# Transposing z with VectorE blocks and DMA instead of TensorE, and multiplying it by u on POOL

## Chip, cores and metric

One core of one Trainium2 chip runs the kernel. The metric is device time in microseconds: the median of three runs for the kernel before, beside one profiled execution. Engines are named as in the profile: PE is TensorE, DVE VectorE, ACT ScalarE, POOL GpSimd, and SP the engine whose queue issues every transfer of this kernel.

## The reference

The input is x of 1 x 2048 x 512 in float32. With h = 16 heads of 32 it is, cut to what matters:

```python
xn = layernorm(x)
q = k = elu(heads(xn @ Wqk + bqk))
v = heads(silu(xn @ Wv + bv));  u = silu(xn @ Wu + bu)
kv = einsum('bhnd,bhne->bhde', k, v)           # sums over all 2048 tokens
o = einsum('bhnd,bhde->bhne', q, kv)           # back to 2048 x 512
z = (o - mean(o)) / sqrt(var(o) + eps)
s = (u * (z * ln_g + ln_b)) @ Wo + bo
f = (silu(xn @ w_gate.T) * (xn @ w_up.T)) @ w_down.T   # 2048 hidden units
out = x + s * silu(f)
```

## The kernel before

**Tiles and passes.** The tokens lie in four tiles of 512. Pass 0 (p = 0) handles tiles 0 and 1 together, pass 1 tiles 2 and 3. A pass runs two k groups, two u groups, and then eight chunks c of 256 hidden units: a group gate(p, c), a group up(p, c), and the down projection of the chunk before. The sum kv is complete only in pass 1, so the rest of the attention branch for all four tiles (s = 0 to 3) is spread over the chunks of pass 1.

**Groups.** A group is a 2x2 block product done with seven block products instead of eight (`run_group`). Each block product is two 128-row steps of three matmuls (high x high, low x high, high x low parts, float32r, 128x512 each), so 42 matmuls. VectorE and ScalarE drain the banks and form the four blocks: ScalarE's `snapshot`, then `u_sums`, `c22`, `c21`, `c12` on VectorE. The seventh product of a group (weights S4) needs the group's `c22` to be done. The down projection is also done by seven (`project_down_by_seven`), in two halves g_ = 0 and 1 of 21 matmuls; its operands are three h sums that POOL and VectorE form (`h_sums`) and split in high and low parts.

**A chunk of pass 1 on TensorE.** Group gate(1, c); first half of the down projection of chunk c-1; first three products of up(1, c); second half of the down projection; then, in the odd chunks, `attend(c // 2)`, which writes o of a tile to banks 4 to 7, tokens across the partitions, and in the even chunks 2, 4 and 6 `transpose_z(c // 2 - 1)`: sixteen 128x128 transposes of z into the same banks, features across the partitions; then the other four products of up(1, c). A chunk takes 31.3 us.

**The attention branch.** In chunk c odd VectorE takes the statistics of o (`ln_scale_of`) and POOL the power -0.5 (`power`). In the next, even chunk, VectorE normalises o from the banks into `half_of(rb, 0)` (`z_blocks`), two blocks ahead of `c22` of the gate group and two behind it; the first half of the down projection waits for that, as it needs the banks. TensorE transposes z at the end of that chunk. ScalarE applies ln_g and ln_b from the banks into `half_of(rb, 1)` (`zgs`). VectorE multiplies by u in `half_of(ra, 1)` (`y_products`), just ahead of the blocks of up(1, c) (`up_blocks`). SP stores y of tiles 0 to 2 to `y_dram` and loads the next u. Tile 3 has its turn after the last chunk, ahead of which stands `project_out(0)`.

**Who is in order.** Each engine runs its program in the order written; waits are on semaphores. POOL's work in pass 1 is small: `power` in the odd chunks, `h_sums` at the end of each chunk (four sums and splits of h for the next), and after the last chunk the four low halves of Wo (`wo_split`), for which `project_out(0)` waits step by step, the low parts of y of tile 1, and the last additions. SP issues per chunk the operand loads of the next groups (`load_ops`), the two parts of wd (`load_wd_second` for the second half, `load_wd` for the next chunk's first), and the loads and stores of q, u, y.

Of the kernel before, what the change touches and what calls it, by code (L numbers as in the profile page):

```python
# [12 lines left out]
P = 128  # L13
TILE = 512
# [21 lines left out]
def build(nc, x, xT, w_in, w_down, w_v, w_o, bqk, bu, bo, ln_g, ln_b, bv, outT):  # L36
# [13 lines left out]
    with ctx:  # L50
# [9 lines left out]
        q_dram = scratch("q_dram", (NT, P, NK, TILE))  # L60
        u_dram = scratch("u_dram", (NT, P, NK, TILE))
# [129 lines left out]
        zt_ready = sem("zt_ready")  # L191
        zg_done = sem("zg_done")
# [199 lines left out]
        def _(sp):  # L392
# [117 lines left out]

            def store_rows(i):
# [35 lines left out]
            for p in range(2):  # L547
# [14 lines left out]
                for c in range(NCP):  # L562
# [26 lines left out]
                    if p == 1 and c >= 1:  # L589
                        load_wd_second(c - 1)  # L590
                        load_wd(c)
                    if p == 0 and c == 1:

                        sp.wait_ge(kv_added, 1 + 2)
                        for j in range(2):
                            sp.wait_ge(q_stored[j], 16)
                        load_x_spread(2)
                        load_x_spread(3)
                        for j in range(2):
                            sp.dma_start(half_of(ra, j), xT[:, :, (2 + j) * TILE:(3 + j) * TILE]).then_inc(xt_ready[j], 16)  # L600
                    if p == 1 and c == 0:
# [6 lines left out]
                    s = c // 2  # L608
                    if p == 1 and c % 2 == 0 and 2 <= c <= 6:

                        sp.wait_ge(o_ready, NB * s)
                        sp.dma_start(half_of(ra, 0), q_dram[s]).then_inc(q_loaded, 16)
                    if p == 1 and c == 4:
                        sp.wait_ge(w_split, splits(v_ring(1), 5))
                        sp.dma_start(raw[:, :, :], w_o).then_inc(wo_loaded, 16)
                    if p == 1 and c == 1:
                        sp.dma_start(half_of(ra, 1), u_dram[0]).then_inc(u_loaded, 16)
                    if p == 1 and c % 2 == 1 and c >= 3:

                        sp.wait_ge(y_stored, 16 * s)  # L620
                        sp.dma_start(half_of(ra, 1), u_dram[s]).then_inc(u_loaded, 16)
                    if p == 1 and c == 3:
                        sp.dma_start(raw_down[:, :, :], y_dram[0][:, 0:2, :]).then_inc(y_loaded[0], 16)
                        sp.dma_start(wsum[:, :, :].rearrange("p a n -> p (a n)"),
                                     y_dram[0][:, 2:4, :].rearrange("p a n -> p (a n)")).then_inc(y_loaded[0], 16)
                    if p == 1 and c < NCP - 1:
                        load_ops(up(p, c + 1))
                    if p == 1 and c % 2 == 0 and 2 <= c <= 6:

                        sp.wait_ge(y_done, NK * s)  # L630
                        sp.dma_start(y_dram[s - 1], half_of(ra, 1)).then_inc(y_stored, 16)
# [18 lines left out]
            sp.wait_ge(zt_ready, NK * NT)  # L650
# [15 lines left out]
        def _(pool):  # L666
# [89 lines left out]

            def token_sum_fourth():

                b21 = two(ra, 1)
                pool.wait_ge(t_sum_dve, 6)  # L760
                pool.tensor_tensor(two(rb, T4), b21, two(rb, T2), ALU.subtract).then_inc(t_sum_pool, 1)
# [50 lines left out]
            for c in range(NCP):  # L812
                if c % 2 == 1:
                    power(NT + c // 2)
                if c < NCP - 1:
                    h_sums(NCP + c)
# [16 lines left out]
        def _(act):  # L833
# [244 lines left out]
            def zgs(s):  # L1078
                if s >= 1:
                    act.wait_ge(y_done, NK * s)  # L1080
                for m in range(NK):
                    act.wait_ge(zt_ready, NK * s + m + 1)
                    act.activation(half_of(rb, 1)[:, m, :], bank[4 + m][:, :], ACT.Identity,
                                   bias=cols[:, LNB, m:m + 1], scale=cols[:, LNG, m:m + 1]).then_inc(zg_done, 1)
# [17 lines left out]
            for p in range(2):  # L1102
# [32 lines left out]
                for c in range(1, NCP):  # L1135
# [19 lines left out]
                    if p == 1 and c % 2 == 0:  # L1155
# [17 lines left out]
        def _(dve):  # L1173
# [339 lines left out]
            def z_blocks(s, blocks):  # L1513
                if s >= 1:
                    dve.wait_ge(zt_ready, NK * s)
# [3 lines left out]
                z_apply(NT + s, o_block, half_of(rb, 0), blocks)  # L1519

# [24 lines left out]
            for p in range(2):  # L1545
# [28 lines left out]
                for c in range(1, NCP):  # L1574
# [26 lines left out]
                    if p == 1 and c % 2 == 0:  # L1601
                        y_products(c // 2 - 1)
# [31 lines left out]
        def _(pe):  # L1634
# [168 lines left out]
            def project_down_by_seven(C, g_):  # L1803
# [10 lines left out]
                for n, (b, op, ho) in enumerate(steps):  # L1814
# [6 lines left out]
                    if g_ == 0 and n < 4 and c >= 1:  # L1821
# [4 lines left out]
                        elif c >= 2:  # L1826
                            pe.wait_ge(zg_done, NK * (c // 2 - 1) + b + 1)
# [73 lines left out]
            for p in range(2):  # L1901
# [15 lines left out]
                for c in range(1, NCP):  # L1917
# [7 lines left out]
                    def rest_of_down():  # L1925
# [3 lines left out]
                        else:  # L1929
                            transpose_z(c // 2 - 1, C - 1)  # L1930
# [52 lines left out]
```

## Time and profile before

| | us |
|---|---|
| median of 3 runs | 692.27 (691.77 to 693.53) |
| profiled execution | 692.08 |
| its span | 690.3 |
| PE busy | 680.4 |
| DVE busy | 489.8 |
| POOL busy | 333.5 |
| ACT busy | 277.6 |

The span runs from the first to the last instruction of the profile. Busy shares are means over the whole span; POOL works mostly in pass 0. The line PEclk gives the clock that TensorE was granted in each of 40 slices, in tenths.

### The profile page before, as it was taken

To read this page: it belongs to the slowest core of one execution; us is meant where nothing else is said; L and a number is where in the kernel's file an instruction comes from. 1 tells how busy PE (TensorE), PEld (TensorE's weight loads), DVE (VectorE), ACT (ScalarE), POOL (GpSimd) and SP (SyncE) were. 2 spreads that over 40 slices of the span, in tenths; PEclk is the share of its full clock that TensorE was granted. 3 is DMA by queue.
4 is the path that set the end of the run, shared out by engine and by line. 5 is a ranking of instruction groups with operands and counts; after the bars stand their busy time and mean duration, and the time that the engine had idled before them with its cause. 6 is when DMAs were issued, how large, how long until landed. Compare 5 with 4: busy or idle time off the path is not lost.

```text
span 690.3 us, 10369 instructions
## 1 busy us (share of the span) xinstructions
PE 680.4 (99%) x3624; PEld 563.6 (82%) x3624; DVE 489.8 (71%) x751; ACT 277.6 (40%) x477; POOL 333.5 (48%) x310
## 2 busy tenths in 40 slices
PE   8999999999999999999999999999999999999997
PEld 7778788888887788888888878888888888888886
DVE  6795365667579568778554366878797788969884
ACT  4578744345243434345455422225042313341340
POOL 4568679696778959782000004224050404134542
PEclk9999999999999999999999999999999999999999
DMA  6159987997848667460688865649595965724683
GB/s 233 57 208 349 355 290 259 310 397 268 306 134 295 233 227 270 176 221 33 214 305 290 295 231 161 232 149 359 155 318 174 373 213 177 259 78 147 250 315 143
DMA packets 99027, 163.25 MB, mean 236 GB/s; under 512 B 9888, under 2 KB 47008, under 8 KB 96160
## 3 DMA queue, kind: packets, MB, share of 16 engines
q1 hardware_dynamic: 98976, 162.58, 67.7%
q8 instruction: 30, 0.49, 0.3%
q14 instruction: 21, 0.17, 0.1%
HBM read 94.12 MB, written 68.43 MB: 235 GB/s over the span
## 4 chain that ended last, share of the span: by engine, by line
PE 89%; DVE 8%; issue 2%; DMA 1%; ACT 1%; SPq 0%; POOL 0%; DVEq 0%; ACTq 0%; POOLq 0%
PE bank L1637 28%; PE bank L1639 28%; PE bank L1638 28%; PE bank L1841 2%; PE bank L1850 1%; PE bank L1771 1%; PE bank L1760 1%; DMA raw<-in_w_v 1%; DVE stats L1176 1%; DVE f L1508 1%; DVE hb L1351 1%; DVE hb L1410 1%; DVE xt_lo L1276 1%; DVE ra L1228 0%; DVE xt_lo L1531 0%
## 5 line engine op out<-in xcount | busy, mean ns | idle before, releaser
L1637 PE MATMUL bank<-xt_hi,wop_hi 128*128 128x512 f32 x352 | 138.0, 392 | 1.3 <-DVE u L1334 1.1
L1639 PE MATMUL bank<-xt_hi,wop_lo 128*128 128x512 f32 x352 | 137.0, 389 | 0.0
L1638 PE MATMUL bank<-xt_lo,wop_hi 128*128 128x512 f32 x352 | 137.0, 389 | 0.0
L1637 PE MATMUL bank<-xb_hi,wop_hi 128*128 128x512 f32 x272 | 106.6, 392 | 0.0
L1639 PE MATMUL bank<-xb_hi,wop_lo 128*128 128x512 f32 x272 | 105.9, 389 | 0.0
L1638 PE MATMUL bank<-xb_lo,wop_hi 128*128 128x512 f32 x272 | 105.9, 389 | 0.0
L741 POOL TENSOR_TENSOR hb<-hb 128x512 f32<-128x512 f32 x7 | 11.3, 1615 | 179.5 <-DVE hb L1433 179.5
L1063 ACT ACTIVATE h_hi<-hb 128x512 fp32r<-128x512 f32 x57 | 34.3, 631 | 126.1 <-DVE hb L1410 125.2
L1637 PEld LDWEIGHTS bank<-xt_hi,wop_hi 128*128 128x128 f32 x352 | 66.1, 188 | 16.3 <-DVE u L1334 2.3
L1637 PE MATMUL bank<-h_hi,wd 128*128 128x512 f32 x200 | 78.2, 391 | 0.1
L1638 PE MATMUL bank<-h_lo,wd 128*128 128x512 f32 x200 | 77.8, 389 | 0.0
L1639 PE MATMUL bank<-h_hi,wd 128*128 128x512 f32 x200 | 77.8, 389 | 0.0
L1639 PEld LDWEIGHTS bank<-xt_hi,wop_lo 128*128 128x128 f32 x352 | 66.1, 188 | 13.8
L1638 PEld LDWEIGHTS bank<-xt_lo,wop_hi 128*128 128x128 f32 x352 | 66.1, 188 | 13.3
L1351 DVE TENSOR_TENSOR g<-bank,u 128x512 f32<-128x512 f32 x54 | 36.9, 688 | 38.4 <-PE bank L1639 37.0
L1508 DVE TENSOR_TENSOR f<-f,bank 128x512 f32<-128x512 f32 x64 | 43.7, 684 | 28.1 <-PE bank L1639 28.0
L1490 DVE TENSOR_TENSOR f<-f,bank 128x512 f32<-128x512 f32 x90 | 58.6, 684 | 4.5
L1637 PEld LDWEIGHTS bank<-xb_hi,wop_hi 128*128 128x128 f32 x272 | 51.1, 188 | 11.0 <-DVE g L1351 0.5
L1639 PEld LDWEIGHTS bank<-xb_hi,wop_lo 128*128 128x128 f32 x272 | 51.0, 188 | 10.7
L1638 PEld LDWEIGHTS bank<-xb_lo,wop_hi 128*128 128x128 f32 x272 | 51.1, 188 | 10.3
L1329 DVE TENSOR_TENSOR u<-bank,u 128x512 f32<-128x512 f32 x40 | 27.5, 686 | 44.3 <-PE bank L1639 36.8
L695 POOL TENSOR_TENSOR wop_lo<-wsum,wop_hi 128x512 fp32r<-128x512 f32 x40 | 53.7, 1364 | 0.0
(158 smaller groups left out, 1265.6 us busy)
## 6 DMA issues: line engine op xcount, KB each, us to landing
ops_dram<-wop_hi SPq DMA_DIRECT2D x60, 256.0 KB, 4.5
ops_dram<-wop_lo SPq DMA_DIRECT2D x60, 256.0 KB, 4.5
wop_hi<-ops_dram SPq DMA_DIRECT2D x60, 256.0 KB, 3.4
wop_lo<-ops_dram SPq DMA_DIRECT2D x60, 256.0 KB, 4.4
raw<-in_w_in SPq DMA_DIRECT2D x20, 512.0 KB, 4.1
wd<-seven_dram SPq DMA_DIRECT2D x7, 896.0 KB, 6.1
raw_down<-in_w_down SPq DMA_DIRECT2D x8, 512.0 KB, 5.5
q_dram<-rb SPq DMA_DIRECT2D x4, 1024.0 KB, 6.6
```

The costliest lines, as they stand in the source:

```text
L695: pool.tensor_tensor(wop(wop_lo, gamma, op, ops), src, f32(wop(wop_hi, gamma, op, ops)), ALU.subtract)\
L741: pool.tensor_tensor(h_sum(T3), b22, b12, ALU.subtract).then_inc(ht_sum, 1)
L1063: act.activation(h_hi[:, i, :], hb[:, i, :], ACT.Copy).then_inc(h_rounded, 1)
L1176: dve.bn_stats(stats[:, n % 2, b, :], source).then_inc(ln_stats, 1)
L1329: dve.tensor_tensor(u2[:, :], bank[BB][:, :], u2[:, :], ALU.add).then_inc(u2_done, 1)
L1351: return dve.tensor_tensor(dst, bank[psum][:, :], u[:, :], ALU.add)
L1490: dve.tensor_tensor(dst, dst, bank[4 + b][:, :], ALU.add).then_inc(f_added, 1)
L1508: dve.tensor_tensor(f[:, n, :], f[:, n, :], source, ALU.add).then_inc(f_added, 1)
L1637: pe.matmul(out, w[0], a[0], start=first, stop=False, skip_group_check=onto)
L1638: pe.matmul(out, w[0], a[1], start=False, stop=False, skip_group_check=onto)
L1639: return pe.matmul(out, w[1], a[0], start=False, stop=last, skip_group_check=onto)
L1841: last = pe.matmul(bank[4 + b][:, m * P:(m + 1) * P], half_of(ra, 0)[:, m, b * P:(b + 1) * P], kvblk[:, m, :], start=True, stop=True)
```

## The change

For tiles 0 to 2 (s = 0 to 2) TensorE no longer transposes z. Tile 3 is left as it was.

- **VectorE, even chunks:** `z_turn(s)` stands where `y_products(s)` stood. It is four transposes, each of one 128x512 block of z in 32x32 pieces, from `half_of(rb, 0)` into `raw`.
- **SP:** at the end of the even chunk `raw` is stored to a new scratch tensor (`turn_store`, 1 MB), where the y store stood. In the next, odd chunk, between the second part of wd and the next chunk's wd, four loads of 32 partitions each (`turn_load`, 256 KB each) bring the pieces to their place in `half_of(rb, 0)`. The y store moves to the end of the odd chunk, the loads of u for tiles 1 and 2 and the load of y of tile 0 one chunk back, the load of Wo from chunk 4 to the end of chunk 6, behind the last z store. The load of u of tile 3 follows the last y store, after the chunks.
- **ScalarE:** `zgs(s)` moves one chunk back, waits for the loads and reads SBUF instead of the banks.
- **POOL, odd chunks 3, 5, 7:** a new `y_products(s)`, four 128x512 multiplications by u, between `power` and `h_sums` (in chunk 7, between `power` and the low halves of Wo).
- **TensorE:** 48 transposes fall away, with the waits of the down projection for `zg_done`. `z_blocks(s)` now waits for `zg_done` instead.

```diff
+            def turn_store(n, region, stored):
+                sp.dma_start(turn_dram[n].rearrange("g p x -> p g x"), region).then_inc(stored, 16)
+
+            def turn_load(n, region, loaded):
+                for g_ in range(P // DH):
+                    own = slice(g_ * DH, (g_ + 1) * DH)
+                    sp.dma_start(region[own, :, :], turn_dram[n][g_].rearrange("(g p) x -> p g x", p=DH)).then_inc(loaded, 16)
...
                     if p == 1 and c >= 1:
                         load_wd_second(c - 1)
+                    if p == 1 and c % 2 == 1 and c >= 3:
+
+                        sp.wait_ge(z_turn_stored, 16 * (c // 2))
+                        turn_load(NT + c // 2 - 1, half_of(rb, 0), z_turn_loaded)
+                    if p == 1 and c >= 1:
                         load_wd(c)
...
                     if p == 1 and c % 2 == 0 and 2 <= c <= 6:
+                        sp.wait_ge(z_turned, NB * (c // 2))
+                        turn_store(NT + c // 2 - 1, raw[:, :, :], z_turn_stored)
+                    if p == 1 and c == 6:
+                        sp.wait_ge(z_turn_stored, 16 * (NT - 1))
                         sp.dma_start(raw[:, :, :], w_o).then_inc(wo_loaded, 16)
...
                     if p == 1 and c % 2 == 1 and c >= 3:
 
-                        sp.wait_ge(y_stored, 16 * s)
-                        sp.dma_start(half_of(ra, 1), u_dram[s]).then_inc(u_loaded, 16)
...
+                        sp.wait_ge(y_done, NK * (c // 2))
+                        sp.dma_start(y_dram[c // 2 - 1], half_of(ra, 1)).then_inc(y_stored, 16)
+            sp.wait_ge(y_stored, 16 * (NT - 1))
+            sp.dma_start(half_of(ra, 1), u_dram[NT - 1]).then_inc(u_loaded, 16)
...
+            def y_products(s):
+                pool.wait_ge(u_loaded, 16 * (s + 1))
+                for m in range(NK):
+                    pool.wait_ge(zg_done, NK * s + m + 1)
+                    pool.tensor_tensor(half_of(ra, 1)[:, m, :], half_of(ra, 1)[:, m, :], half_of(rb, 1)[:, m, :], ALU.mult)\
+                        .then_inc(y_done, 1)
...
                 if c % 2 == 1:
                     power(NT + c // 2)
+                if c % 2 == 1 and c >= 3:
+                    y_products(c // 2 - 1)
                 if c < NCP - 1:
                     h_sums(NCP + c)
...
-                    act.wait_ge(zt_ready, NK * s + m + 1)
-                    act.activation(half_of(rb, 1)[:, m, :], bank[4 + m][:, :], ACT.Identity,
+                    if s < NT - 1:
+                        source = half_of(rb, 0)[:, :, m * P:(m + 1) * P].rearrange("p g (b n) -> p g b n", b=NB)
+                        out = half_of(rb, 1)[:, m, :].rearrange("p (b g n) -> p g b n", b=NB, n=DH)
...
-                    if p == 1 and c % 2 == 0:
+                    if p == 1 and c % 2 == 1 and c >= 3:
                         zgs(c // 2 - 1)
...
+            def z_turn(s):
+                dve.wait_ge(z_normal, NB * (s + 1))
+                if s == 0:
+                    dve.wait_ge(w_split, splits(v_ring(1), 5))
+                else:
+                    dve.wait_ge(z_turn_stored, 16 * s)
+                for b in range(NB):
+                    dve.transpose(raw[:, :, :].rearrange("p g (m b n) -> p g m b n", m=NK, b=NB)[:, :, :, b, :],
+                                  half_of(rb, 0)[:, b, :].rearrange("p (m g n) -> p g m n", m=NK, n=DH)).then_inc(z_turned, 1)
...
                     if p == 1 and c % 2 == 0:
-                        y_products(c // 2 - 1)
+                        z_turn(c // 2 - 1)
...
                         if c % 2 == 1:
                             attend(c // 2, C - 1)
-                        else:
-                            transpose_z(c // 2 - 1, C - 1)
```

## Rows read from the trace of the kernel before

**Rows 1.** The page: busy time and share of the span; granted clock by slice.
```profile
PE 680.4 (99%) x3624; PEld 563.6 (82%) x3624; DVE 489.8 (71%) x751; ACT 277.6 (40%) x477; POOL 333.5 (48%) x310
...
PEclk9999999999999999999999999999999999999999
```

**Rows 2.** Timeline of PE around the output projection: start, duration, engine, line, operation.
```profile
629.52 0.39 PE L1637 MATMUL bank<-xt_hi,wop_hi 128*128 128x512 f32 x1
...
640.17 0.39 PE L1639 MATMUL bank<-xt_hi,wop_lo 128*128 128x512 f32 x1
640.70 0.47 PE L1637 MATMUL bank<-h_hi,wd 128*128 128x512 f32 x1
```

**Rows 3.** Timeline, chunk 3 into chunk 4, of POOL, DVE and PE.
```profile
500.02 1.01 POOL L670 TENSOR_TENSOR rstd<-veps,half 128x4 f32<-128x4 f32 x1 [15.32 <-DVE veps L1185]
...
503.35 0.68 DVE L1414 TENSOR_TENSOR h_lo<-hb,h_hi 128x512 fp32r<-128x512 f32 x1
...
504.55 0.68 DVE L1414 TENSOR_TENSOR h_lo<-hb,h_hi 128x512 fp32r<-128x512 f32 x1
...
511.84 1.52 DVE L1199 TENSOR_SCALAR rb<-bank,moments,rstd 128x512 f32<-128x512 f32 x2
...
513.51 0.47 PE L1637 MATMUL bank<-h_hi,wd 128*128 128x512 f32 x1
```

**Rows 4.** Timeline, chunk 6 into chunk 7, of PE, DVE and POOL.
```profile
590.14 1.91 PE L1850 MATMUL bank<-ident,rb 128*128 128x128 f32 x16
...
592.35 0.39 PE L1639 MATMUL bank<-xt_hi,wop_lo 128*128 128x512 f32 x1
...
591.71 2.63 DVE L1525 TENSOR_TENSOR ra<-ra,rb 128x512 f32<-128x512 f32 x4 [0.60 <-ACT rb L1083]
594.26 0.68 DVE L1351 TENSOR_TENSOR hb<-bank,u 128x512 f32<-128x512 f32 x1
...
595.98 0.39 PE L1637 MATMUL bank<-xb_hi,wop_hi 128*128 128x512 f32 x1
...
609.05 1.30 POOL L755 TENSOR_TENSOR t<-hb,t 128x512 fp32r<-128x512 f32 x1 [0.74 <-ACT t L907]
...
610.94 0.39 PE L1637 MATMUL bank<-t,wd 128*128 128x512 f32 x1
```

**Rows 5.** Groups by line and shape: busy us, mean ns of one, idle before.
```profile
L755 POOL TENSOR_TENSOR xb_lo<-hb,xb_hi 128x512 fp32r<-128x512 f32 x14 | 17.9, 1299 | 0.0
...
L1487 DVE COPY f<-bank 128x512 f32<-128x512 f32 x8 | 5.1, 684 | 0.0
...
L1276 DVE TENSOR_TENSOR xt_lo<-rb,xt_hi 128x1024 fp32r<-128x1024 f32 x8 | 10.2, 1270 | 0.0
...
L1083 ACT ACTIVATE rb<-bank,cols 128x512 f32<-128x512 f32 x16 | 11.1, 778 | 26.6 <-PE bank L1850 26.6
```

**Rows 6.** Timeline of POOL and DVE in chunk 7, after power.
```profile
626.60 6.67 POOL L819 TENSOR_TENSOR wop_lo<-raw,wop_hi 128x512 fp32r<-128x512 f32 x4
...
629.23 1.18 DVE L1531 TENSOR_TENSOR xt_lo<-wsum,xt_hi 128x512 fp32r<-128x512 f32 x1
...
632.04 2.38 DVE L1410 TENSOR_TENSOR hb<-hb,g 128x512 f32<-128x512 f32 x2
```

**Rows 7.** Timeline of SP and ACT, and transfers by line: size, us to landing.
```profile
485.00 3.06 SPq L461 DMA_DIRECT2D wd<-seven_dram  x6
...
501.70 1.17 ACT L1063 ACTIVATE h_hi<-hb 128x512 fp32r<-128x512 f32 x2 [13.53 <-DVE hb L1410]
...
598.37 0.43 SPq L631 DMA_DIRECT2D y_dram<-ra  x1
...
y_dram<-ra SPq DMA_DIRECT2D x3, 1024.0 KB, 8.7
```

**Rows 8.** Timeline of POOL and PE ahead of the second output projection.
```profile
646.35 5.06 POOL L823 TENSOR_TENSOR xb_lo<-raw,xb_hi 128x512 fp32r<-128x512 f32 x4 [13.07 <-ACT xb_hi L1100]
...
653.34 0.48 PE L1637 MATMUL bank<-xb_hi,wop_hi 128*128 128x512 f32 x1
```

More of the change, by code:

```diff
@@ L60, in build @@
         q_dram = scratch("q_dram", (NT, P, NK, TILE))
+        turn_dram = scratch("turn_dram", (2 * NT, P // DH, P, TILE))
         u_dram = scratch("u_dram", (NT, P, NK, TILE))
@@ L191, in build @@
         zt_ready = sem("zt_ready")
+        z_turned = sem("z_turned")
+        z_turn_stored = sem("z_turn_stored")
+        z_turn_loaded = sem("z_turn_loaded")
         zg_done = sem("zg_done")
@@ L509, in store_u, with turn_store_k, turn_load_k @@
                       .then_inc(u_stored[g_], 16)
+            def turn_store(n, region, stored):
[4 more added lines that the diff above has]
+                    sp.dma_start(region[own, :, :], turn_dram[n][g_].rearrange("(g p) x -> p g x", p=DH)).then_inc(loaded, 16)
+            def turn_store_k(t):
+                sp.wait_ge(k_turned, NK * (t + 1))
+                turn_store(t, knat_home(t), k_turn_stored)
+            def turn_load_k(t):
+                sp.wait_ge(k_turn_stored, 16 * (t + 1))
+                turn_load(t, knat_home(t), k_turn_loaded[t])
             def store_rows(i):
@@ L600, in _ @@
                             sp.dma_start(half_of(ra, j), xT[:, :, (2 + j) * TILE:(3 + j) * TILE]).then_inc(xt_ready[j], 16)
+                    if p == 1 and c % 2 == 0 and 2 <= c <= 6:
+                        sp.wait_ge(o_ready, NB * (c // 2))
+                        sp.dma_start(half_of(ra, 0), q_dram[c // 2]).then_inc(q_loaded, 16)
+                    if p == 1 and c == 1:
+                        sp.dma_start(half_of(ra, 1), u_dram[0]).then_inc(u_loaded, 16)
+                    if p == 1 and c in (4, 6):
+                        sp.wait_ge(y_stored, 16 * (c // 2 - 1))
+                        sp.dma_start(half_of(ra, 1), u_dram[c // 2 - 1]).then_inc(u_loaded, 16)
+                    if p == 1 and c == 4:
+                        sp.dma_start(raw_down[:, :, :], y_dram[0][:, 0:2, :]).then_inc(y_loaded[0], 16)
+                        sp.dma_start(wsum[:, :, :].rearrange("p a n -> p (a n)"),
+                                     y_dram[0][:, 2:4, :].rearrange("p a n -> p (a n)")).then_inc(y_loaded[0], 16)
+                    if p == 1 and c < NCP - 1:
+                        load_ops(up(p, c + 1))
                     if p == 1 and c == 0:
@@ L649, in _ @@
                 store_out(0, m, out_done_pool, m + 1)
-            sp.wait_ge(zt_ready, NK * NT)
+            sp.wait_ge(zt_ready, NK)
             sp.dma_start(gate_of(1), g_dram[1]).then_inc(g_loaded[1], 16)
@@ L1080, in zgs @@
                     act.wait_ge(y_done, NK * s)
+                if s < NT - 1:
+                    act.wait_ge(z_turn_loaded, 16 * (P // DH) * (s + 1))
                 for m in range(NK):
-                    act.wait_ge(zt_ready, NK * s + m + 1)
-                    act.activation(half_of(rb, 1)[:, m, :], bank[4 + m][:, :], ACT.Identity,
+                    if s < NT - 1:
+                        source = half_of(rb, 0)[:, :, m * P:(m + 1) * P].rearrange("p g (b n) -> p g b n", b=NB)
+                        out = half_of(rb, 1)[:, m, :].rearrange("p (b g n) -> p g b n", b=NB, n=DH)
+                    else:
+                        act.wait_ge(zt_ready, m + 1)
+                        source, out = bank[4 + m][:, :], half_of(rb, 1)[:, m, :]
+                    act.activation(out, source, ACT.Identity,
                                    bias=cols[:, LNB, m:m + 1], scale=cols[:, LNG, m:m + 1]).then_inc(zg_done, 1)
@@ L1514, in z_blocks @@
                 if s >= 1:
-                    dve.wait_ge(zt_ready, NK * s)
+                    dve.wait_ge(zg_done, NK * s)
                 else:
@@ L1519, in z_blocks @@
                 z_apply(NT + s, o_block, half_of(rb, 0), blocks)
+            def z_turn(s):
+                dve.wait_ge(z_normal, NB * (s + 1))
+                if s == 0:
+                    dve.wait_ge(w_split, splits(v_ring(1), 5))
+                else:
+                    dve.wait_ge(z_turn_stored, 16 * s)
+                for b in range(NB):
+                    dve.transpose(raw[:, :, :].rearrange("p g (m b n) -> p g m b n", m=NK, b=NB)[:, :, :, b, :],
+                                  half_of(rb, 0)[:, b, :].rearrange("p (m g n) -> p g m n", m=NK, n=DH)).then_inc(z_turned, 1)
             def y_products(s):
@@ L1825, in project_down_by_seven @@
                             pe.wait_ge(z_normal, NB * ((c - 1) // 2 + 1))
-                        elif c >= 2:
-                            pe.wait_ge(zg_done, NK * (c // 2 - 1) + b + 1)
                     elif g_ == 1 and n < 4:
```

16 lines of the change are left out of this document (removed).

## The prediction

> **What bounds the kernel now.** I read the page first: TensorE is busy for 680.4 of 690.3 us, at a granted clock of nine tenths or more in every slice; VectorE has 71%, POOL 48%, ScalarE 40% [rows 1]. So a microsecond taken from TensorE's stream is a microsecond gained, and one during which TensorE waits is lost; nothing else counts. The timeline of TensorE gives the pace: 47 steps between 629.52 and 640.17, so 0.2266 us for each 128x512 matmul [rows 2]. Then I read VectorE and POOL in the second pass, where the change sits, because the averages hide how full single stretches are: from 503.35 to 514 VectorE has no idle time [rows 3].
>
> **What is removed.** The 16 transposes of a tile start at 590.14, and the third matmul behind them at 592.35 [rows 4]. Without them that third one would start at 590.14 + 2 x 0.227 = 590.59. Each tile gives 1.76 us, three tiles 5.28 us. I count the whole of it, since TensorE does not wait in this stretch. The fourth tile keeps its transposes.
>
> **Even chunks (2, 4, 6): four VectorE transposes in place of four products.** The old products began at 591.71 and took 2.63 us, after waiting for ScalarE; then the first block sum came at 594.26 [rows 4]. The new transposes wait for nothing and start when the adds into f end, at 591.71 less the 0.60 of waiting, 591.1. The trace shows no transpose. Nearest is a copy of one source of the same 512 elements, 0.68 us [rows 5], and such operations follow each other every 0.60 us (the third of a row starts at 504.55, the first at 503.35) [rows 3]; a pass over twice the elements takes 1.27 [rows 5]. I take 0.60, as the same number of elements is streamed; the bounds are 0.60 and 1.27. The block sum then starts at 591.02 + 2.4 = 593.4, which is 0.85 earlier than before, while TensorE has become 1.76 earlier: VectorE has lost 0.9 against it. TensorE's seventh product of the group started at 595.98 and will be due at 594.22; the sum ends at 594.1, just in time. The last link behind is POOL's fourth split of the h sums, which ended at 610.35 for a product at 610.94 [rows 4], a slack of 0.59. It becomes a stall of 0.3 us, three times: +0.9. With transposes of 1.27 VectorE is 2.7 later still and the stall 3.0, or +9 in all.
>
> The Trainium skill (Vector Engine (DVE) Microarchitecture Reference, The reshape front-end and per-opcode configuration) says that the transpose path is pipelined to one element per cycle and lane. By it the transposes cost what the copy costs and the sum stays; by the double-length row it would be 8 us more. No row shows which.
>
> **Odd chunks (3, 5, 7): four products on POOL.** Alone, such an operation takes POOL 1.30 us [rows 5]. Between 626.60 and 633.27 POOL ran four in 6.67 us, 1.67 each, while VectorE's operations with both inputs in SBUF took 1.18, and a pair 2.38, against 0.68 [rows 3, 6]. Set side by side, each such VectorE operation ends 0.6 us after a POOL operation ends: they take turns, and who comes second waits for the other's end.
>
> The Trainium skill (GPSIMD Engine Reference, Key points) says that POOL and VectorE share their SBUF interfaces and contend when VectorE has two SBUF inputs. Where the products are put, that rule speaks against the change; the numbers of its cost come from the rows.
>
> I play that through in chunk 3. POOL's power ends at 501.03 [rows 3]. VectorE has one operation of the kind ahead of the products, so these run 501.5 to 502.7 and 502.7 to 503.95. VectorE's split at 503.35 waits to 503.95; POOL's third product waits to 504.55 and ends 505.8; VectorE's next waits for it, POOL's fourth runs 506.4 to 507.65, and the third in VectorE's row of three waits for that. The row of three, which ended at 505.2, ends at 508.3: 3.1 us late. Behind it VectorE has no gap, down to the normalised z at 513.36, for which TensorE's matmul of 513.51 already waits now [rows 3]. So TensorE gets 3.05 us in chunk 4, and again in chunk 6 for chunk 5: +6.1. POOL's own h sums, which wait for VectorE, start as late, but TensorE is then late by the same. Bounds: 0, if POOL does all the waiting; 4 x 1.25 = 5 per chunk, if VectorE waits for all four.
>
> **Chunk 7 and the output projection.** There POOL's next work is not an h sum but the four low halves of Wo, which now start at 626.60, directly behind power [rows 6]. The output projection starts at 629.52 with a product that needs the first of them [rows 2]. The four products come ahead: 626.60 + 6.67 = 633.27, one turn of VectorE (its second product of the pair, 0.5), and 1.25 for the first low half: 635.0. TensorE stands from 629.52 to 635.0, 5.5 us. The three others need 1.9 each with turns, and a step of the projection takes 2.72, so they keep ahead. The 0.30 between 640.17 and 640.70 (less one pace), a wait for z, falls away. Net +5.2; without contention 5 x 1.28 from 626.60 gives 633.0, net +3.2.
>
> **Queues.** On SP the store of the last y now waits for POOL, and the loads of u, g and two y's wait behind it: products done 633.3, a store of 1 MB lands 8.7 later by the median of three that had other transfers beside them [rows 7], then four loads. POOL's splits of the second y ended at 651.41 for a projection at 653.34 [rows 8]. By my count the chain ends 5 to 8 us later and TensorE 5.2 later, with 1.9 of room: nothing at the low end, about 1 at the high end; I take 0. The z load adds four DMAs of 256 KB behind the second part of wd, whose last issue ends at 488.06; SP is then idle, so nothing of its queue is moved. With four issues of 0.4 and a landing of 8.7 it is there by 498.4, and ScalarE's four scalings of 0.78 end at 501.5, against its next rounding at 501.70 [rows 5, 7]: just hidden; each microsecond more is one for which ScalarE, and VectorE's splits behind it, stand. The z store goes where the y store stood, and the y store moves to the odd chunks, behind POOL's products, with the next operand loads behind it; those have a whole group of products before they are used. Wo's load now waits for the last z store, issued at 598.37 in the y store's place [rows 7], so it lands 2 x 8.7 later, 616, or some 5 us sooner if the queue is empty; behind it on ScalarE stands the snapshot that VectorE's sums of the last group need. I estimate 0 to 2 us from that and take 0.
>
> **Sum.** -5.3 + 0.9 + 6.1 + 5.2 = +6.9 us. The profiled execution took 692.08 (span 690.3), so 699.0; the median is 0.19 above it, so 699.2.
>
> **Rivals.**
> Forecast, own range 696.5 to 702: 0.50.
> The clock falls in the stall: TensorE stands 5.5 us in one piece, and nothing here stood so long, so the clock of [rows 1] proves nothing for it. If it resumes at 1.2 GHz, the 12 matmuls of the first step take 2.7 us more: 702. Chance 0.15. The Trainium skill (TensorE: Matmul & The Clock Gate, Part 1) says that an idle engine is throttled and must work before the clock comes back.
> POOL's products cost VectorE nothing, as POOL does the waiting: -5.3 + 0.9 + 5.2 = +0.8, 693.1. For it: the turns depend on who comes first. Against: all of VectorE's operations in [rows 6] waited. Chance 0.15.
> Faster: the low halves of Wo are ready in time and the chunks lose nothing, which leaves -5.3 + 0.9, 687.9. It decides at 629.52: five POOL operations must fit in the 2.9 us from 626.60, 0.58 each, or the products stand elsewhere. Chance 0.07, for an order or a wait that I misread.
> Dearer transposes, or z loads that land after ScalarE needs them: 6.9 + 8 by the double-length row, 707. For it: neither has a row. Chance 0.13.
>
> **Numbers.** A measurement of this kernel tells 0.3%, 2.1 us, from no change. Faster: 0.07. Within: most of the 693.1 case, 0.13. Slower: 0.80. The range leaves out 687.9 and 707 and keeps the rest: 693.0 to 704.5.
>
> **What would show it.** TensorE: no transposes but 16, a gap near 5 us ahead of the output projection released by POOL's low halves, gaps that add to 3 us at the end of the gate groups of chunks 4 and 6, released by VectorE, and 0.3 in the odd ones. VectorE: transposes of 0.68, and splits of 1.2 to 1.8 us in chunks 3 and 5. POOL: twelve products of 1.3 to 1.7. I am wrong if POOL's products leave VectorE's durations at 0.68, if transposes last over 1 us, or if ScalarE waits for the z load past 501.

## The result: 712.6 us, 2.8% slower

The changed kernel takes 712.63 us in the median of four runs (711.28 to 713.94), against 692.75 for the kernel before on the same chip: ratio 1.0284, 95% interval 1.027 to 1.0299. The profiled execution took 713.94 us with a span of 712.2. The forecast was 699.2, with a range to 704.5: the sign was right, and the loss three times as large as the 6.9 us worked out. Two of the executions used below, one of 1383.11 us (products_on_vector) and one of 852.05 us (the kernel before beside it), were in a slow state and are left out of every ratio.

The page of the changed kernel, against [rows 1]: TensorE's busy time rose by 5 us though it runs 48 operations fewer, and the granted clock dips in two places.

```profile
PE 685.3 (96%) x3576; PEld 562.4 (79%) x3576; DVE 498.1 (70%) x751; ACT 278.1 (39%) x477; POOL 351.9 (49%) x322
...
PEclk9999999999999999999999999999999899998999
```

What TensorE waited for, over the whole span of the changed kernel (releaser, total us, times, longest). There are two waits of more than 5 us. The second is the one forecast; the first had been costed at nothing.

```profile
PE bank L1692 <- DMA wd<-seven_dram: 6.3, 2, 5.1
PE bank L1692 <- POOL wop_lo L857: 5.3, 1, 5.3
PE bank L1826 <- issue: 3.2, 2, 2.0
PE bank L1692 <- DVE g L1396: 2.0, 2, 1.0
PE bank L1692 <- DVE u L1379: 1.9, 4, 0.6
```

The timeline of TensorE at the two, the first in chunk 5 and the second at the output projection, which answers to [rows 2]. Up to each stall a matmul starts every 0.227 us; behind it one every 0.43.

```profile
556.21 0.39 PE L1694 MATMUL bank<-xt_hi,wop_lo 128*128 128x512 f32 x1
561.67 0.80 PE L1692 MATMUL bank<-h_hi,wd 128*128 128x512 f32 x1 [5.07 <-DMA wd<-seven_dram]
562.26 0.63 PE L1693 MATMUL bank<-h_lo,wd 128*128 128x512 f32 x1
...
643.60 0.39 PE L1694 MATMUL bank<-xb_hi,wop_lo 128*128 128x512 f32 x1
649.26 0.80 PE L1692 MATMUL bank<-xt_hi,wop_hi 128*128 128x512 f32 x1 [5.27 <-POOL wop_lo L857]
649.85 0.63 PE L1693 MATMUL bank<-xt_lo,wop_hi 128*128 128x512 f32 x1
```

The windows of the changed kernel around the first stall (busy us by engine, then granted clock, DMA share, GB/s): 0.50 is the level of 1.2 GHz, and the DMA engines were full, at a share above 1, while TensorE waited.

```profile
556.00:560.00 4.00, 0.60 (x3) 0.17 (x1) 0.76 (x2) 0.00 (x0) 0.00 (x0) 0.87 1.15 321
560.00:564.00 4.00, 2.33 (x6) 1.87 (x7) 0.64 (x1) 0.00 (x0) 0.00 (x0) 0.50 1.12 168
```

I then set the start of every group of products of the second pass beside the same group in the kernel before. The steps in that lateness give this account, next to the terms forecast:

```
                                               forecast   measured
start, before the change begins to act            0         +3.4
three times 16 transposes gone                   -5.3       -5.0
even chunks                                      +0.9       +1.2
odd chunks 3 and 5                               +6.1       +5.5
output projection, the stall itself              +5.2       +5.1
second half of wd late, chunk 5                   0         +5.2
queue, chunk 7 (wd, then Wo's chain)              0         +2.1
matmuls at 1.2 GHz behind the two stalls          0         +4.4
sum (spans 690.3 and 712.2)                      +6.9      +21.9
```

So the queue cost 7.3. In chunk 7 TensorE lost 1.5 ahead of the second half of wd and then 0.6 ahead of `attend`, where it waited for VectorE. Of the 4.4, 1.9 come in chunk 5 and 2.5 in the output projection.

The operations themselves, by line (ns: min, median, max; then first and last start), against the 1299, 684 and 778 ns of [rows 5]. The transposes last 670 ns; four take 2.48 from 604.49, so 0.60 each.

```profile
L790 POOL TENSOR_TENSOR ra<-ra,rb x12: 1289/1738/1757, 503.2 to 645.8; 128x512 f32<-128x512 f32 x12
...
L1573 DVE STREAM_TRANSPOSE raw<-rb x12: 668/670/705, 468.8 to 606.3; 128x512 f32<-128x512 f32 x12
...
L1128 ACT ACTIVATE rb<-rb,cols x12: 798/800/814, 498.5 to 637.8; 128x512 f32<-128x512 f32 x12
```

Timeline of chunk 3 of the changed kernel, DVE and then POOL; it answers to [rows 3].

```profile
505.52 1.21 DVE L1459 TENSOR_TENSOR h_lo<-hb,h_hi 128x512 fp32r<-128x512 f32 x1
506.65 1.78 DVE L1455 TENSOR_TENSOR hb<-hb,g 128x512 f32<-128x512 f32 x1
508.35 1.78 DVE L1459 TENSOR_TENSOR h_lo<-hb,h_hi 128x512 fp32r<-128x512 f32 x1
510.05 0.68 DVE L1396 TENSOR_TENSOR hb<-bank,u 128x512 f32<-128x512 f32 x1
...
503.17 6.42 POOL L790 TENSOR_TENSOR ra<-ra,rb 128x512 f32<-128x512 f32 x4
```

While POOL's four products run, from 503.17 to 509.6, VectorE's operations with two inputs in SBUF take 1.2 to 1.8 us; the one that reads a bank of PSUM keeps its 0.68.

Timeline of POOL in chunk 7, against [rows 6]: the products take the place of the low halves of Wo, which come 6.5 us later.

```profile
640.94 6.59 POOL L790 TENSOR_TENSOR ra<-ra,rb 128x512 f32<-128x512 f32 x4
647.49 5.09 POOL L857 TENSOR_TENSOR wop_lo<-raw,wop_hi 128x512 fp32r<-128x512 f32 x3
```

Timeline of SP's issues around the end of chunk 4, in the kernel before and then in the changed kernel, with chunk 7 of the changed kernel behind them; it answers to [rows 7]. This view holds the part that I had missed.

```profile
528.00 0.94 SPq L612 DMA_DIRECT2D ra<-q_dram  x1
528.99 0.43 SPq L615 DMA_DIRECT2D raw<-in_w_o  x1
...
535.49 0.85 SPq L631 DMA_DIRECT2D y_dram<-ra  x1
...
546.89 5.00 SPq L461 DMA_DIRECT2D wd<-seven_dram  x8
```

```profile
532.90 0.97 SPq L629 DMA_DIRECT2D ra<-q_dram  x1
533.92 0.89 SPq L635 DMA_DIRECT2D ra<-u_dram  x1
534.86 0.73 SPq L637 DMA_DIRECT2D raw_down<-y_dram  x1
535.63 0.43 SPq L638 DMA_DIRECT2D wsum<-y_dram  x1
...
542.68 0.89 SPq L516 DMA_DIRECT2D turn_dram<-raw  x1
...
550.49 7.17 SPq L465 DMA_DIRECT2D wd<-seven_dram  x8
557.71 1.98 SPq L521 DMA_DIRECT2D rb<-turn_dram  x4
...
610.18 1.69 SPq L516 DMA_DIRECT2D turn_dram<-raw  x1
622.32 0.34 SPq L654 DMA_DIRECT2D raw<-in_w_o  x1
622.70 4.03 SPq L465 DMA_DIRECT2D wd<-seven_dram  x8
```

Ahead of the second half of wd that chunk 5 needs stand now q, u, y of the first tile and the z store, 4 MB, besides the weights; before, they were q, Wo and the store of y, 3 MB. TensorE's first product waits for the fourth of the eight loads. Before, the eight issues took 5.00 us from 546.89, the fourth load landed at 552.81, and the product started at 552.86 with no more than 0.04 lost: it was just in time already. Now the issues took 7.17, and the fourth load landed at 561.6:

```profile
552.05 9.57 DMA wd<-seven_dram
```

In chunk 7 SP stood for 10.4 us, to 622.32, for the landing of the z store, because Wo is loaded into the buffer that the store reads, and the second half of wd was queued behind Wo. That is the wait of 1.5. A second chain leaves the same store and ends later. This is the critical path there, the chain that ended last (start, us, what):

```profile
610.18 12.12 DMA turn_dram<-raw
622.32 5.06 DMA raw<-in_w_o
...
629.07 0.49 ACT u L967
629.59 0.70 DVE u L1374
...
634.72 3.82 PE bank L1894 x32
```

ScalarE rounds Wo ahead of its snapshot (u, L967), VectorE's sums wait for the snapshot, and `attend` (L1894) waits for the banks that they empty. By this path the 2.1 us of chunk 7 belong to this chain as a whole, and the 1.5 for wd lie inside it; z_transfers_tiny below bears that out in part.

### The profile page after: what moved, and what is told of

Same layout as the page of the kernel before. It is cut to its first block, busy times and chain, and to the rows that moved or that the text cites. A ratio compares the mean times of both kernels' runs of the same rounds, so it can differ in the third digit from the quotient of the medians.

```text
span 712.2 us, 10297 instructions
## 1 busy us (share of the span) xinstructions
PE 685.3 (96%) x3576; PEld 562.4 (79%) x3576; DVE 498.1 (70%) x751; ACT 278.1 (39%) x477; POOL 351.9 (49%) x322
## 4 chain that ended last, share of the span: by engine, by line
PE 78%; DVE 10%; DMA 5%; issue 3%; POOL 3%; ACT 1%; SPq 0%; DVEq 0%; POOLq 0%
PE bank L1692 25%; PE bank L1693 24%; PE bank L1694 24%; PE bank L1894 2%; DMA turn_dram<-raw 2%; DMA wd<-seven_dram 1%; DVE hb L1455 1%; PE bank L1815 1%; DVE f L1535 1%; POOL ra L790 1%; DVE hb L1396 1%; DVE h_lo L1459 1%; PE bank L1826 1%; DMA raw<-in_w_v 1%; DVE stats L1221 1%
## 5 line engine op out<-in xcount | busy, mean ns | idle before, releaser
L1692 PE MATMUL bank<-xt_hi,wop_hi 128*128 128x512 f32 x352 | 139.8, 397 | 8.3 <-POOL wop_lo L857 5.3
```

The source lines that it names most:

```text
L1692: pe.matmul(out, w[0], a[0], start=first, stop=False, skip_group_check=onto)
```

## Experiments

Four runs that undo one thing each; all are the changed kernel with one thing altered.

**y loaded later.** The load of y of the first tile leaves chunk 4.

```
-                    if p == 1 and c == 4:
+                    if p == 1 and c == 5:
                         sp.dma_start(raw_down[:, :, :], y_dram[0][:, 0:2, :]).then_inc(y_loaded[0], 16)
```

> The changed kernel with one edit: the 1 MB load of y of tile 0 moves from chunk 4 to chunk 5. Theory (a backlog in the queue): in chunk 4 more than 9 MB stand ahead of or beside the second half of wd, about 1 MB more than before, so it lands late and TensorE stands 5.1 us, then runs 1.9 us longer at the lower clock. With 1 MB less the second half lands about 2.5 us sooner by the rate of 390 GB/s, so the stall falls to 2 or 3 us and the clock may hold: 3 to 7 us off 712.6, so 706 to 710. Rival (the z store itself, in 2 KB pieces across four regions, holds the queue whatever stands beside it): no change in that stall, 712.

Measured: 706.66 us (704.86 to 711.22), ratio to before 1.0202 (1.016 to 1.0244), so 6 us less than the changed kernel. The lateness gained at the second half of wd in chunk 5 fell from 5.2 to 1.9 us, and no slow matmuls follow that wait; the odd chunks (2.7 each) stayed, and so did the output projection (7.0 against 7.6). By these two profiles the megabyte ahead of wd was worth 3.3 us and, with it, the clock. The size is loose: wo_low_first and products_on_vector below keep all of these loads, and lost 3.6 and 3.4 us there in their profiles, not 5.2. So it is 1.5 to 3.3; the 6 us of the medians, clock included, speak for the upper end.

```profile
PE bank L1692 <- POOL wop_lo L857: 5.3, 1, 5.3
PE bank L1692 <- DMA wd<-seven_dram: 2.3, 2, 1.7
```

**POOL's products made thin.** POOL multiplies one column in 512; waits and transfers stay.

```
-  pool.tensor_tensor(half_of(ra, 1)[:, m, :], half_of(ra, 1)[:, m, :], half_of(rb, 1)[:, m, :], ALU.mult)
+  pool.tensor_tensor(half_of(ra, 1)[:, m, 0:1], half_of(ra, 1)[:, m, 0:1], half_of(rb, 1)[:, m, 0:1], ALU.mult)
```

> The changed kernel with POOL's twelve multiplications cut to one column of 512, so most of z never reaches y; every wait stays. Theory (POOL and VectorE take turns at SBUF, and the low halves of Wo stand behind the products): the 2.7 us lost in each of chunks 3 to 4 and 5 to 6 vanish, and the 5.4 us in front of the output projection with the 2.2 us of lower clock behind it as well, so 13 us off 712.6: 699.6, with VectorE's splits back at 0.68. Rival (VectorE falls behind in those chunks because the adds and statistics reach it later, not because of POOL): only the output projection gains, 705.

Measured: 698.21 us (695.99 to 702.37), ratio 1.0065 (1.0036 to 1.0095), 14.4 less. Lateness in the odd chunks: 0.0; at the output projection: 0.6. The wait for wd in chunk 5 stayed (4.8 us), and so did the clock fall behind it (2.5 us) and 2.0 of the 2.1 in chunk 7. The first fence is its TensorE at that wait, the second its VectorE in chunk 3: the same lines that took 1.2 to 1.8 take 0.69.

```profile
555.76 0.80 PE L1692 MATMUL bank<-h_hi,wd 128*128 128x512 f32 x1 [4.73 <-DMA wd<-seven_dram]
556.36 0.63 PE L1693 MATMUL bank<-h_lo,wd 128*128 128x512 f32 x1
```

```profile
502.73 0.69 DVE L1459 TENSOR_TENSOR h_lo<-hb,h_hi 128x512 fp32r<-128x512 f32 x1
503.32 0.69 DVE L1455 TENSOR_TENSOR hb<-hb,g 128x512 f32<-128x512 f32 x1
503.93 0.69 DVE L1459 TENSOR_TENSOR h_lo<-hb,h_hi 128x512 fp32r<-128x512 f32 x1
```

So the two POOL terms are separate from the queue term: here they go and it stays, and in y0_load_later they stay and it shrinks.

**Low halves of Wo first.** In chunk 7 POOL makes the last four products behind the four low halves.

```
-                if c % 2 == 1 and c >= 3:
+                if c in (3, 5):
                     y_products(c // 2 - 1)
...
+            y_products(2)
```

> The changed kernel with one edit: POOL forms the four low halves of Wo ahead of the last four products, not behind them. Theory: the 5.4 us in front of the output projection and the 2.2 us of lower clock behind it go, 7.5 us off 712.6: 705, unless the last y, now later by 6 us, with the four loads that stand behind its store, holds the second output projection; then up to 4 us come back there: 705 to 709. Rival (the low halves would be late anyway, since Wo arrives late from behind the z store): 710 or more.

Measured: 713.55 us (713.25 to 714.95), ratio 1.0295 (1.0273 to 1.0317): no gain, a miss. The time is the rival's (710 or more), but not by its reason: the low halves came in time, and the stall ahead of the output projection went. In its place 4.2 us appeared at the last products with wd and 4.0 at the second projection, with 1.5 and 2.6 more at 1.2 GHz behind them:

```profile
PE bank L1693 <- DVE rb L1245: 4.3, 1, 4.3
PE bank L1693 <- POOL xb_lo L862: 3.7, 1, 3.7
```

Behind the low halves the four products still take 6.83 us beside VectorE, whose operations on the way to z took up to 1.78, so z came late; and the last y was stored later, so the load that the splits of the second y wait for landed later. The products were on the path at both places.

**No traffic for z.** Each store and load that turns z moves 64 elements of a row; all waits stay.

```
-  sp.dma_start(turn_dram[n].rearrange("g p x -> p g x"), region)
+  sp.dma_start(turn_dram[n][0:1, :, 0:64].rearrange("g p x -> p g x"), region[:, 0:1, 0:64])
...
-  sp.dma_start(region[own, :, :], turn_dram[n][g_].rearrange("(g p) x -> p g x", p=DH))
+  sp.dma_start(region[own, 0, 0:64], turn_dram[n][0][own, 0:64])
```

> The changed kernel with the z stores and z loads cut to 64 elements a row of one region, so 6 MB of transfers are left out and z is wrong; every wait stays. Theory (backlog): the wd stall of chunk 5 goes with its clock, 7 us, and since Wo no longer waits 12 us for a store, the 1.4 and 0.7 us of chunk 7 go too: 9 us off 712.6, 703.5. Rival (the order on SP's queue alone does it, not the volume): under 2 us off, 711.

Measured: 703.67 us (701.71 to 705.61), ratio 1.0149 (1.012 to 1.0177). The wait for wd cost 1.6 us in chunk 5, with no slow matmuls behind it; the output projection cost its 7.2. So the megabyte of the z store ahead of wd is worth 1.8 us (against wo_low_first and products_on_vector) to 3.6 (against the changed kernel), much like the megabyte of y. In chunk 7 the wait for wd went, but 1.0 us stayed, most of it ahead of `attend`: the z store, 32 KB by this edit, still took 9.5 us to land, against 12.1 for the megabyte, and Wo and the snapshot followed it on the critical path as before.

Next come four kernels that place the work elsewhere. In all of them POOL makes its products in chunks 4 and 6, where it has room, and in chunk 7 ahead of power, so that their stores and the next loads of u move too; y of the first tile is loaded later, and Wo when the buffer is free. The "two tiles" kernels leave the third tile's transposes on TensorE; the "split" kernels make two transposes at once and two behind a later sum.

```
-                if c % 2 == 1 and c >= 3:
-                    y_products(c // 2 - 1)
+                if c in (4, 6, 7):
+                    y_products({4: 0, 6: 1, 7: 2}[c])
```

> The changed kernel with its products and transfers placed elsewhere: POOL multiplies tiles 0 and 1 in chunks 4 and 6, behind its h sums, where VectorE works on the banks, and tile 2 in chunk 7 ahead of power; the y stores and u loads follow that, the load of y of tile 0 goes to chunk 5, and Wo is loaded in chunk 7 behind the last z load and rounded behind the z scalings. Theory (each loss of the changed kernel came from where the work stood, only 0.4 us per even chunk from VectorE's transposes themselves): against the kernel before 3 x 1.67 gained, 3 x 0.4 lost, 0 to 2 us in chunk 7, so 2 to 4 us faster: 689 to 691 beside 693.0. Rival (6 MB of z transfers and the extra work cost wherever they stand): 696 or more.

> As the kernel with three tiles moved, but only tiles 0 and 1 go by VectorE and DMA; tile 2 keeps its transposes on TensorE in chunk 6, ScalarE scales it there, and Wo is loaded in chunk 5. Theory: 2 x 1.67 gained, 2 x 0.4 lost, nothing in chunk 7: 2.5 us faster, 690.5 beside 693.0. Rival (transfers cost wherever they stand): 693 or more.

> Three tiles moved, and of each tile's four VectorE transposes two stand ahead of the block sum as before and two behind the h sum for T1. Theory (the 0.4 us per even chunk is POOL's fourth split, late because four transposes delay the h sums): that stall goes, 1.2 us below the kernel with three tiles moved. Rival (the 0.4 us come from the block sum of the seventh product): the same gain; rival two (the stall comes from ScalarE or the wd load): no difference.

> Two tiles moved with the transposes split in the same way. Theory: 2 x 0.4 us below the kernel with two tiles moved, 689.7 beside 693.0. Rival: no difference to it.

Measured, against 693.67 for the kernel before on that chip:

```
                    median   ratio (95% interval)       late at wd, chunk 5   output projection
three_tiles_moved   695.61   1.0019 (0.9996 to 1.0042)        1.8                  1.9
two_tiles_moved     695.12   1.0022 (1.0005 to 1.0038)        2.6                  0
three_tiles_split   695.95   1.0035 (1.0020 to 1.0050)        2.1, +1.6 clock      2.7
two_tiles_split     695.72   1.0029 (1.0011 to 1.0046)        2.9                  0
```

The last two columns are us in the profiled execution; that of three_tiles_moved took 692.81, 2.8 below its median, so its column understates. The odd chunks cost nothing, but for 0.4 us in chunk 3 of the split kernels: 18 us of the 20 were a matter of where the products and transfers stand. None beats the kernel before. Of what TensorE had gained from the start of the second pass to chunk 5 (2.5 us in three_tiles_moved), it gave back 1.8 in one wait for wd, and 1.9 at the output projection. Splitting the transposes made each even chunk worse, 0.9 instead of 0.4 us: the theory of that expectation fell.

Three runs to pin down the rest. The first thins the queue in chunk 4 further and shares out POOL's work in chunk 7 (k counts the low halves of Wo; the index of y_dram changes with the wait):

```
-                    y_products({4: 0, 6: 1, 7: 2}[c])
+                    y_products({4: 0, 6: 1, 7: 2}[c], range(0, 2 if c == 7 else NK))
...
+                if k < 2:
+                    y_products(2, range(2 + k, 3 + k))
...
-                    if p == 1 and c in (4, 6):
+                    if p == 1 and c in (5, 6):
-                        sp.wait_ge(y_done, NK * (c // 2 - 1))
+                        sp.wait_ge(y_done, NK * (c - 4))
```

> Three tiles moved as in three_tiles_moved, with two edits more. The store of the first y and the load of u(1) go from the busy chunk 4 to chunk 5, so that the second half of wd has less ahead of it there; and in chunk 7 POOL's order is products 0 and 1, power, Wo low half 0, product 2, low half 1, product 3, low halves 2 and 3. Theory of the queues: the 1.8 us wait for wd in chunk 5 shrinks to under 0.5, the 1.9 us ahead of the output projection to under 0.5, and the whole comes to -5.0 (transposes) + 1.2 (even chunks) + 0.5 = 3.3 us faster than before, about 689.5, less up to 2 for a slow beginning. Rival: the load of u and the store of y only move the crowding into chunk 5, where the wait comes at the first half of the next wd or at z of chunk 6, and the whole stays within 1 us of three_tiles_moved (695.6 against 693.7).

Measured: 695.35 us (692.36 to 699.6) against 693.37, ratio 1.0032 (1.0011 to 1.0053). The rival was right on the total and on the crowding: the wait in chunk 5 went, and 2.4 us came at the same place of chunk 6, the second half of wd, behind the store of y and the load of u that had moved there. Around the output projection 2.3 us went to its operands and the norm of z, and then 1.3 to POOL's splits.

```profile
585.23 0.50 PE L1696 MATMUL bank<-h_hi,wd 128*128 128x512 f32 x1 [2.24 <-DMA wd<-seven_dram]
```

The next is the kernel before with one line of transpose_z changed, so that 4 transposes of a tile are left of 16:

```
-                    for b in range(NB):
+                    for b in range(NB if s == NT - 1 else 1):
```

> The kernel before, where TensorE makes only 4 of 16 transposes of z for tiles 0, 1 and 2 (z of these tiles is left mostly unmade): nothing is added anywhere. 36 transposes less are 36 x 0.11 = 4.0 us. Theory: the gain of chunk 4 is given back within 12 us at the second half of wd, which landed just in time before, so the wait there grows by up to 1.2 us, and the other two tiles keep theirs: 2.7 faster, 690.0. Rival: all 4.0 are kept (688.7), the queue being no bound on the kernel before; then the wd stall of the changed kernel is wholly from the transfers that it adds and reorders.

Measured: 692.16 us (690.33 to 697.29), ratio 0.9994 (0.9969 to 1.0019): no gain that can be told, so neither the 690.0 nor the 688.7. Each tile gave back only 0.53 us. From the first of the four left to the next product 1.13 us passed, where 16 had taken 1.91; at least the last of them waited for its bank, which VectorE empties:

```profile
468.09 0.76 PE L1850 MATMUL bank<-ident,rb 128*128 128x128 f32 x3
469.12 0.33 PE L1850 MATMUL bank<-ident,rb 128*128 128x128 f32 x1 [0.27 <-DVE f L1490]
```

The gain of 1.1 by chunk 5 was halved by a new wait for wd (0.6), as the theory said of that place. Its profile is also 3.5 us late at 418 us, where it has the very instructions of the kernel before; so the 3.4 of my account is no effect of the change.

The last of the three is the changed kernel with y_products taken from POOL and called on VectorE, behind the sums that scale the norm:

```
+                        if c >= 3:
+                            y_products(c // 2 - 1)
```

> The changed kernel with its twelve products back on VectorE, in the odd chunks behind the sums that scale the norm; POOL has none. All transfers stay. Theory: the stall ahead of the output projection goes with the clock fall behind it (-7.7 against the changed kernel), the odd chunks keep 2.4 to 2.8 us each, now of VectorE's own time (4 x 0.68), and the waits for wd stay: about 705. Rival: VectorE has room for four products in an odd chunk, since the lateness there came from taking turns alone; then the odd chunks' 5.5 go too and it is about 700.

Measured: 704.00 us in the median of three, ratio 1.0143 (1.0109 to 1.0177), about the total that the theory had, but by other parts: each odd chunk cost 1.5 us, not 2.4 to 2.8, and the output projection kept 3.0 us, where I had expected none. VectorE doing the four products itself, in chunk 3:

```profile
502.36 2.50 DVE L1571 TENSOR_TENSOR ra<-ra,rb 128x512 f32<-128x512 f32 x4
```

That is 1.5 us late for TensorE, against 2.7 when POOL did them: work handed to POOL here cost more than VectorE's doing it.

**No traffic for z in three_tiles_moved.** three_tiles_moved with the same two edits as in z_transfers_tiny. The expectation speaks of k too; but this kernel turns only z: the functions that would turn k stand in it and nothing calls them, and the profile has 3 stores and 12 loads of the scratch tensor, all of z.

> three_tiles_moved (three tiles transposed by VectorE, POOL's products in chunks 4, 6 and 7), with the stores and loads that turn k and z cut to 64 elements of a row each, so z and k are left wrong, and their 2 MB a tile leave the queue; all instructions of the engines stay. It closes the account. Theory: what is left against the kernel before once POOL's products cost nothing is the queue. Then the wait for wd in chunk 5 goes (1.8 us) and the sum is -5.0 for the transposes, +1.2 for the even chunks, +1.5 at the output projection, 2.3 less than before, some 691.4 against 693.7, ratio 0.996 to 0.998. Rival: the second half of wd waits for other transfers all the same (1.5 us or more), and the time stays that of three_tiles_moved, ratio 1.000 to 1.004.

Measured: 689.74 us (687.81 to 692.91) against 693.6, ratio 0.9944 (0.9923 to 0.9964), 3.9 us faster. There is no wait for wd in it at all, and from the start of the second pass it gains 3.85 us, the -5.0 + 1.2 of the account. That is more than the 2.3 expected, as the 1.9 at the output projection went too. So the transposes' gain is real, and what eats it is the way of the blocks through the queue.

## Why the prediction was wrong

The step that failed is **Queues**, which the sum took at 0. It cost 7.3 us: 5.2 in chunk 5, from a load that the prediction does not name, and 2.1 in chunk 7, from a chain that it names and sizes at 0 to 2. The fall of the clock behind the first of these waits cost 1.9 more. The other terms came within 0.6 of their forecasts.

**What bounds the kernel** held: each step in TensorE's lateness is a microsecond of the whole.

**Transposes gone:** -5.3 forecast, -5.0 measured (1.67 a tile).

**Even chunks:** 0.3 each forecast, 0.4 measured. The transposes run at 0.60 each, as taken, and the block sum starts 2.40 behind the first of them (604.49, 606.89), where it started 2.55 behind the first product and after a wait of 0.60 [rows 4]. (The 591.02 in the working should be the 591.1 of the line before it; 0.1 changes nothing.) The Trainium skill (Vector Engine (DVE) Microarchitecture Reference, The reshape front-end and per-opcode configuration) has the transpose path at one element per cycle and lane; by that rule they cost what a copy costs, and the trace agrees: 670 ns against the copy's 684 [rows 5].

**Odd chunks:** 3.05 each forecast, 2.7 measured; TensorE loses it in three waits for u, g and hb, not at z of 513.51 alone [rows 3]. pool_products_thin shows that all of it comes of POOL's products, as 0 is left, and VectorE's lines fall back to 0.69. The Trainium skill (GPSIMD Engine Reference, Key points) has the two engines share their SBUF interfaces; by that rule the operations with two SBUF inputs slow and the one that reads PSUM does not, and chunk 3 shows both, at 1.78 and 0.68.

**Chunk 7:** a stall of 5.5 forecast, 5.4 measured, by the same chain.

**Queues:** 0 forecast, 7.3 measured. "Those have a whole group of products before they are used" was true of the operand loads, for which TensorE never waited, and it was the wrong question: the load that had no room was one that the change leaves alone, the second half of wd, and what matters is how much is put ahead of it.
For the end of chunk 4 the working has the z store in the place of the y store, but not the loads of u and of the first y that move there, and it counts no megabytes: 3 became 4, in a stretch where the DMA share was already 1.03 (532 to 552 of the kernel before) and wd landed 0.05 us ahead of its use. Each of two of these megabytes, taken out alone, gave back 1.5 to 3.6 us (y0_load_later, z_transfers_tiny); with the z traffic gone and the rest placed elsewhere no wait for wd was left (three_tiles_no_traffic).
In chunk 7 I did see that Wo's load waits for the z store; it landed at 627.4, which is 615.6 on the clock of the kernel before, against the 616 forecast. I also named ScalarE's snapshot behind it, and the critical path went through it. What failed is the size: "I estimate 0 to 2 us from that and take 0", without a working that reaches TensorE, and it was 2.1. I had not seen wd on SP's queue behind Wo, which took the first 1.5 of them.
My own price for late z loads, in the rival at 707, was for ScalarE standing in a way that reaches TensorE. In chunk 3 its scalings began at 498.54, which is 496.4 on the clock of the kernel before, where I had 498.4 for the landing. In chunk 7 it did stand 6.09 us for the z load, to 635.65 (and in chunk 5 13.39, to 567.91), but POOL's products began behind power, at 640.94 and 574.63, and lost nothing by it.

**The clock** was a rival at 0.15, and it happened twice: 2.5 us at the output projection, against 2.7 worked out, and 1.9 in chunk 5, for which I had no stall and so no fall. The Trainium skill (TensorE: Matmul & The Clock Gate, Part 1) says that an idle engine is throttled. The windows agree, with 0.50 around the end of the stall in chunk 5.

**The start**, 3.4 us, is a matter of the execution: the profiles of these kernels lie between 0.2 and 3.8 us late there, the unchanged instructions of few_transposes among them, at 3.5. The profiled execution lies 1.3 above the median. What makes the start vary stays open.

With the measured size of the queue step in its sum, the forecast would have read 699.2 + 7.3 = 706.5, and with the clock 710.9. The rival at 693.1 needed VectorE to keep its durations beside POOL, and they went from 0.69 to as much as 1.78. The rival at 687.9 needed five POOL operations in 2.9 us, and they took 8.3 (640.94 to 649.2). Nearly all the signs that the prediction lists came true, the 5.27 us gap and the 3 us in chunks 4 and 6 among them, while the time was 13 us off: none of them looked at wd.

## What to carry to other kernels

When transfers are added or moved, find the load with the least slack behind them in the same queue, whether or not the change touches it, and count the megabytes put ahead of it where the DMA engines are already full. A gain on the bounding engine is kept only if every deadline downstream has room for it: here the first one, 24 us later, had none. A wait that one names and takes at 0 wants its chain followed to the bounding engine, as much as one that is priced. And before handing an elementwise product to POOL, look at what VectorE does meanwhile: where its operations have two SBUF inputs, its waiting can exceed the work saved.

## What the runs showed of the hardware

- Behind a stall TensorE may run at 1.2 GHz, and the length alone did not decide it. In chunk 5 it did after 4.8 and 5.2 us, and also after 3.6 (wo_low_first), 3.4 (products_on_vector) and 2.1 (three_tiles_split); after 1.6, 1.8, 1.9, 2.6 and 2.9 us (two_tiles_split) it did not. Such a stretch cost 1.5 to 2.6 us. What tells the 2.1 from the 2.9 stays open.
- POOL's product of 128x512 takes 1.29 us alone and 1.74 in turns with VectorE, whose operation goes from 0.69 to 1.2 or 1.78.
- When a store landed hung here on where it stood more than on its own bytes. The 1 MB stores of z, in pieces of 2 KB, landed after 9.7, 11.4 and 12.1 us; cut to 32 KB at the same places (z_transfers_tiny) they still took 7.3, 9.4 and 9.5. The 1 MB store of y, moved to the odd chunks, landed after 4.1, where the kernel before took 8.7 [rows 7].
